# Foreign tiles: who adds the three late products, VectorE ahead of the matmul or TensorE in PSUM

## The edit

VectorE's function `sum_rest`, which added the three late products of a tile into `rest`, goes, with its buffer and its calls. TensorE now multiplies the strict triangle with each late product itself and accumulates the three in PSUM: six matmuls of 512 columns for a tile instead of two (in the first foreign tile instead of four). It waits for GpSimd's products directly. The sum and its result are the same up to rounding.

```diff
--- before.py
+++ after.py
@@ -225,7 +225,6 @@
         upto = [c2.take(KV) for _ in range(2)]
 
         odd = [tern_w[:].rearrange("p b n -> p (b n)"), xT[1][:], place_room]
-        rest = c2.take(KV)
         single = [c2.take(KV), sb("single_b", [P, KV])[:]]
         kmax = cw.take(1)
         kmin = cw.take(1)
@@ -1150,14 +1149,11 @@
                         ge(pe, s("prod_done"), 2 * (g - 1) + h + 1)
                         mm(bank[:, h, :], tri, upto[t % 2][:, at], start=True, stop=False)
 
-                    pe.wait_ge(s("rest_done"), t - NO + 1)
-                    later = [rest] if t > NO else [rest, product_at(t, WANT - 1)]
-                    for i, products in enumerate(later):
-                        if t == NO and i:
-                            pe.wait_ge(s("place_done"), LATE)
+                    for w in range(1, WANT):
+                        pe.wait_ge(s("place_done"), LATE * (t - NO) + BLOCK - WANT + 1 - EARLY + w)
                         for h, at in enumerate(halves):
-                            t_ = mm(bank[:, h, :], before, products[:, at], start=False, stop=(i == len(later) - 1))
-                            if i == len(later) - 1:
+                            t_ = mm(bank[:, h, :], before, product_at(t, w)[:, at], start=False, stop=(w == WANT - 1))
+                            if w == WANT - 1:
                                 t_.then_inc(s("window_ps"), 1)
                     return
                 for h, at in enumerate(halves):
@@ -1611,19 +1607,6 @@
                         link(more)
                 more.then_inc(s("upto_done"), 1)
 
-            def sum_rest(t):
-
-                dve.wait_ge(s("place_done"), LATE * (t - NO + 1) - 1)
-
-                ge(dve, s("window_ps"), 2 * (CH * (t - 1) + 1) if t > NO else 0)
-                two = v_.tensor_tensor(rest, product_at(t, 1), product_at(t, 2), ALU.add)
-                if t == NO:
-                    two.then_inc(s("rest_done"), 1)
-                    return
-                link(two)
-                dve.wait_ge(s("place_done"), LATE * (t - NO + 1))
-                v_.tensor_tensor(rest, rest, product_at(t, 3), ALU.add).then_inc(s("rest_done"), 1)
-
             def heads(ap):
                 return ap.rearrange("p (g d) -> p g d", d=HS)
 
@@ -1858,12 +1841,8 @@
                         sum_early()
                     if t == 1 and c == 2:
                         sum_upto(NO)
-                    if t == 1 and c == CH - 1:
-                        sum_rest(NO)
                     if NO <= t < NF - 1 and c == 1:
                         sum_upto(t + 1)
-                    if NO <= t < NF - 1 and c == 2:
-                        sum_rest(t + 1)
                     if c == CH - 1:
                         if t + 3 < NF:
                             key_max(batch_of(t + 3))
```

## What the kernel has to compute

```python
q = softmax(q, axis=-1) * Hs ** (-0.5)
k_exp = exp(k - max(k, axis=2, keepdims=True))
k_exp_cumsum = cumsum(k_exp, axis=2)
kv_outer = einsum('bhtc,bhtd->bhtcd', k_exp, v)
kv_cumsum = cumsum(kv_outer, axis=2)            # running sum over the tokens
kv = kv_cumsum / (k_exp_cumsum[..., None] + 1e-09)
xo = einsum('bhtc,bhtcd->bhtd', q, kv)
out = xo @ W_out.T
```

## The kernel as it stood

| | before |
|---|---|
| time, median of 3 (lowest, highest) | 603.29 us (602.4, 603.54) |
| span of the profiled execution, slowest core | 601.4 us |
| busy: TensorE, VectorE, ScalarE, GpSimd | 494.9, 496.2, 265.0, 358.3 us |
| chain that ended last: TensorE, VectorE, issue | 36%, 36%, 16% |

### Its profile

One profiled execution on the slowest core, in us unless ns is written; L12 is line 12 of the kernel. 1 busy time (PEld: TensorE's weight loads), 2 busy tenths in 40 slices (PEclk: granted clock), 3 DMA queues, 4 the chain that ended last, 5 costly groups with the idle time before them and its releaser, 6 DMA issues.

```text
span 601.4 us, 6866 instructions; the slowest of 8 cores (595.9 to 601.4 us)
## 1 busy us (share of the span) xinstructions
PE 494.9 (82%) x2126; PEld 333.3 (55%) x2126; DVE 496.2 (83%) x672; ACT 265.0 (44%) x438; POOL 358.3 (60%) x322
## 2 busy tenths in 40 slices
PE   5787778558575949487999999989889998989697
PEld 3454446335243525244776777666657655756475
DVE  0699899999999999999668977878778688888743
ACT  0353415133231515133354556545245743535796
POOL 3349779995929687772045666747756643656100
PEclk8989888779688988979999999989899997989999
DMA  8610101001010100010000000000000000000001
GB/s 232 222 36 1 35 2 36 0 0 36 1 35 0 36 0 2 1 35 1 0 1 1 1 1 2 1 0 2 1 2 0 1 1 1 1 2 0 0 2 35
DMA packets 3076, 11.45 MB, mean 19 GB/s; under 512 B 416, under 2 KB 1008, under 8 KB 2784
## 3 DMA queue, kind: packets, MB, share of 16 engines
q1 hardware_dynamic: 2448, 9.84, 5.3%
q0 software_dynamic: 304, 0.51, 0.4%
q10 hardware_dynamic: 288, 0.66, 0.4%
HBM read 10.49 MB, written 0.52 MB: 18 GB/s over the span
## 4 chain that ended last, share of the span: by engine, by line
PE 36%; DVE 36%; issue 16%; ACT 6%; POOL 4%; DMA 1%; DVEq 0%; ACTq 0%; POOLq 0%
PE bank L1314 6%; PE bank L1315 5%; PE bank L1316 5%; DVE work L1594 3%; DVE x L1619 3%; DVE work L1657 3%; DVE work L1896 3%; DVE prod_b L1675 2%; DVE work L1905 2%; PE bank L1171 2%; PE bank L1345 2%; POOL h_lo L614 2%; DVE work L1651 2%; DVE work L1675 2%; DVE work L1576 2%
## 5 line engine op out<-in xcount | busy, mean ns | idle before, releaser
L614 POOL TENSOR_TENSOR h_lo<-work,h_hi 128x512 fp32r<-128x512 f32 x81 | 105.3, 1302 | 111.3 <-ACT h_hi L863 102.7
L937 ACT ACTIVATE work<-bank,vec 128x512 f32<-128x512 f32 x81 | 55.8, 688 | 88.3 <-PE bank L1316 87.9
L1896 DVE SCALAR_TENSOR_TENSOR work<-bank,vec,work 128x512 f32<-128x512 f32 x81 | 60.8, 750 | 28.8 <-ACT work L937 18.4
L1314 PE MATMUL bank<-t_hi,w_lo 128*128 128x512 f32 x162 | 79.9, 493 | 0.6 <-ACT work L854 0.6
L516 POOL TENSOR_TENSOR x<-work 128x1024 f32<-128x1024 f32 x26 | 57.6, 2216 | 33.4 <-ACT work L693 19.3
L1315 PE MATMUL bank<-t_lo,w_hi 128*128 128x512 f32 x162 | 65.9, 407 | 0.0
L1316 PE MATMUL bank<-t_hi,w_hi 128*128 128x512 f32 x162 | 65.7, 405 | 0.0
L516 POOL TENSOR_TENSOR work<-work 128x1024 f32<-128x1024 f32 x23 | 51.7, 2268 | 18.4 <-ACT work L693 11.4
L1905 DVE TENSOR_TENSOR work<-work,bank 128x512 f32<-128x512 f32 x72 | 49.5, 688 | 15.2 <-PE bank L1345 11.8
L863 ACT ACTIVATE h_hi<-work 128x512 fp32r<-128x512 f32 x81 | 50.6, 625 | 22.6 <-DVE work L1905 13.0
L1151 PE MATMUL bank<-x,shape_c 128*128 128x512 f32 x28 | 22.6, 954 | 34.6 <-DVE prod_b L1675 34.6
(11 more groups left out here) (327 smaller groups left out, 1193.2 us busy)
## 6 DMA issues: line engine op xcount, KB each, us to landing
xT<-in_keys_x SPq DMA_DIRECT2D x8, 512.0 KB, 3.7
x<-in_token_x SPq DMA_DIRECT2D x1, 1792.0 KB, 21.9
x<-in_w_moe SPq DMA_DIRECT2D x1, 1728.0 KB, 16.7
x<-in_token_x SPq DMA_DIRECT2D x1, 512.0 KB, 10.9
tern_w<-in_tern_w SPq DMA_DIRECT2D x1, 512.0 KB, 3.3
out<-work SPq DMA_DIRECT2D x4, 128.0 KB, 2.1
w_l<-in_w_l SPq DMA_DIRECT2D x1, 458.0 KB, 21.7
shape_c<-in_shape_c ACTq DMA_DIRECT2D x1, 384.0 KB, 11.5
```

The costliest lines, as they stand in the source:

```text
L614: pl.tensor_tensor(h_lo[v % DEEP][:], hid[v % DEEP], h_hi[v % DEEP][:].bitcast(F32), ALU.subtract).then_inc(s("h_lo_done"), 1)
L937: a.activation(silu[v % DEEP], bank[:, v % 2, :], ACT.Silu, bias=vcol("b1", u) if u < PAIRS else vcol("sb1")).then_inc(s("silu_done"), 1)
L1314: mm(to, w_lo[:, blk, :], hi, start=start, stop=False)
L1896: v_.scalar_tensor_tensor(upb[v % DEEP], bank[:, 2 + v % 2, :], vcol("b3", u) if u < PAIRS else vcol("sb3"), silu[v % DEEP], ALU.add, ALU. ...
```

## Expected

VectorE was taken to bound the foreign stretch, busy 29.3 of 30.0 us. Additions removed, 34.9 us, less 17 us of exposed matmuls gave 18 us less, from 603.3 to 585 us, range 575 to 597.

## Timing with the edit

Change in run time: -3.4%.

The changed kernel takes 582.61 us against 602.98 us for the kernel before on the same chip: a ratio of 0.9656, 95% interval 0.9635 to 0.9677, 20.4 us less. The forecast was 585 us, 575 to 597. The two times are medians of four executions; the ratio leaves out one execution of the changed kernel, 611.58 us, in which the cores of one die had a clock of 0.82 to 0.83.

A forecast was written before the change was run, and what follows sets the result against it.

The forecast's parts named there:

- 34.9 us of additions: Foreign stretch, VectorE's own chain: removing the 13 additions that sum the late products gains at most 34.9 us, about 6 us per steady tile.
- neither gain nor loss from contention: Removed additions took 2.4 to 3.3 us each, others of that shape 1.69 us; the sum counted nothing for this difference.
- The 17 us of exposed matmuls: Between VectorE's last window of one tile and first of the next: 26 added matmuls expose 17 us over seven tiles.
- 2.3 us was forecast: Steady foreign tile: chain 4 x about 1.1 us longer, about 1.9 us regained from less TensorE idling, 2.3 us exposed.
- 1.1 us for one added matmul: TensorE's chain ahead of a tile's first window: each of four added strict-triangle matmuls costs about 1.1 us.
- the last two tiles, given up to 4 us each: Last two foreign tiles: up to 4 us of the longer matmul chain exposed, as less work hides it.
- additions less exposed matmuls: The forecast's sum for the foreign stretch: 34.9 us removed less 17 us exposed, 18 us less.
- Contention that moves: Rival: GpSimd slows VectorE's remaining additions from 1.7 to 3.3 us, 20 us in all, giving 605 us; slower had chance 0.09.
- The stretch behind the foreign tiles: The part after the foreign tiles should only move forward; no size given.

## Looking back

### Why the prediction was right

**Main cause.** VectorE set the pace of the foreign stretch, the part in which each core works through the tiles of the seven other batches, and 34.9 us of additions left its chain. The stretch took 199.1 to 199.7 us on seven of the eight cores before (201.7 us on the slowest), and takes 182.4 to 182.8 us after. On the slowest core before and one core after, that is 28.6 us less VectorE work and 9.2 us more waiting. With the additions gone and no matmul added (two of the three late products left out of the first window), the kernel took 580.7 us, where the kernel before took 604.1 us beside it: as fast as the changed kernel (582.6 us) within the intervals. So the removed additions are the gain.

**More than half of what was removed was interference.** The prediction took the additions at their traced 2.4 to 3.3 us and counted neither gain nor loss from contention. The same 13 additions with one operand in PSUM took 15.7 us in place of 34.9 us, and the kernel 588.4 us in place of 604.1 us. In the kernel before, each of the 11 additions that began beside one of GpSimd's products or sums ended 1.08 to 1.09 us after that instruction of GpSimd, on all eight cores. The Trainium skill, "SBUF — State Buffer", section "SBUF: two separate sides", says that a VectorE instruction with two SBUF inputs and a GpSimd instruction that reads SBUF hold a shared port pair in turn, each for its whole length. The trace agrees: 1.2 us with one operand from PSUM, up to 3.3 us with both in SBUF while GpSimd ran, and again 1.2 us with both in SBUF for the last tile, when GpSimd had finished its products. Taking the traced durations was right, since they hold this share; it is also why 34.9 us could be removed by work that is 15.7 us long.

**The 17 us of exposed matmuls were mis-sized.** This term of the sum was what VectorE would wait for the longer chain of matmuls. VectorE's waits for the first window of a tile (the first of its four readings of the running sums from PSUM) rose from 1.1 to 12.0 us, so 11 us, and its idle time in the whole run by 9.7 us. In a steady tile 0.3 us was exposed where 2.3 us was forecast. The mechanism was right: TensorE no longer idles 6.8 us ahead, so the triangle matmuls take 1.96 us and not 3.75 us. But the forecast took 1.1 us for one added matmul, and at the full rate it took 0.86 us, as did the two that were there already (the pair took 2.33 us before and 1.88 us after). So the chain grew by about 1.2 us; by the forecast's own prices it is 4 x 1.1 - 1.9 = 2.5 us, a little more than the 2.3 us it wrote. Of the last two tiles, given up to 4 us each, one exposed 2.3 us and the last, with nothing to hide the chain, 5.9 us.

**What the prediction did not see: the added matmuls take the place of another wait.** Without them TensorE idles behind the first window, for ScalarE's copy of the key sums (1.7 to 3.2 us in five tiles of one core), and runs the next matmuls, which form the values, at a lower rate (2.8 to 3.6 us, not 1.95 us). VectorE's waits for first and second windows were 12.0 + 1.5 us with the matmuls and 2.5 + 10.0 us without, on one core each. Filling that gap with matmuls of zeros brought the values back to 1.95 us and a steady tile from 27.6 to 26.2 us, the changed kernel's own length, on the cores whose clock was not low. So "additions less exposed matmuls" adds two terms that depend on each other: with the additions kept, the same matmuls cost about 15 us (ratio 1.0254, 1.0133 to 1.0376); with them gone, about nothing (582.6 against 580.7 us).

**Contention that moves was real but small.** VectorE's whole busy time fell by 31.7 us on the slowest cores and by 29.9 us in the median of the cores, not by 34.9 us. So 3 to 5 us came back in the operations that stayed; the additions from the buffer `single_b` went from 1.51 to 1.80 us each. The rival of the prediction, 20 us of this, did not come about.

**The clock was not the gain.** The mean granted clock of the stretch was 0.86 to 0.90 before, by core, and 0.93 to 0.94 after. Raised to 0.92 to 0.96 in the kernel before by matmuls of zeros, it brought nothing: 607.1 against 604.1 us, ratio 1.0033 (0.9993 to 1.0073). With the additions gone and no matmul added, the gain was there at a clock of 0.87 to 0.91. What the clock does change is the length of single matmuls: the two triangle matmuls took 3.75 us behind 6.8 us of idle time, at a granted clock of 0.50 (1.2 GHz), and 1.96 us behind 0.63 us, at 1.00 (2.4 GHz). The Trainium skill, "TensorE: Matmul & The Clock Gate", section "Part 1: The HAM clock gate", has an idle TensorE fall to half rate, 1.2 GHz. The trace agrees with that for the 6.8 us.

**The sum.** On the slowest core of each kernel, 34.9 us removed - 3.2 us that came back - 9.7 us more idle time = 22.0 us less span (601.4 against 579.4 us); the measured times differ by 20.4 us. The forecast was 34.9 - 17 = 18 us. It came so near partly by luck, as two of its errors cancel in part: 7 us too much for the waits, and nothing for the 3 to 5 us of contention. The stretch behind the foreign tiles mostly moved forward, as forecast: 305.6 us before, 304.0 us after on the cores shown.

Open: how much a pair of cores with a lower clock costs each version, and so whether leaving the last tile to VectorE (589.0 us with such a pair, its other six cores at 574.5 to 577.3 us) is worth anything.

### What to carry to other kernels

Read a removed operation at its traced length, interference included, but ask which wait stands next behind it: here TensorE's wait for ScalarE was hidden and took back what leaving out the matmuls gave. Work added to an engine in a gap that it must wait through anyway cost about nothing here, and kept the rate of what follows; the same work where the chain ahead was already fitted cost about 15 us. Where VectorE adds two SBUF operands beside a busy GpSimd, look for a form with one operand in PSUM: here it took 15.7 us off 604 us, though the PSUM operand of that run was not one of the sum's own.

### What the hardware showed that was not expected

- An addition of 128 x 1,024 took 1.2 us with one operand from PSUM beside a busy GpSimd, 2.4 to 3.3 us on average with both in SBUF, and 1.2 us with both in SBUF when GpSimd was done. The interference stands in the length of the instruction, not in VectorE's idle time: each slowed addition ended 1.08 to 1.09 us after the GpSimd instruction that was running when it began.
- With the additions gone and no matmul added, idle times of 1.7 to 3.2 us on one core ahead of 20 records of small matmuls were followed by 2.8 to 3.6 us for the 16 of the values, where 1.95 us is usual. In the kernel before, an idle time of 0.3 to 2.0 us in the same place left them at 1.95 us. The idle time alone does not decide it: on another core a gap of 2.7 us left them at 1.95 us too.
- Two neighbouring cores at a clock of 0.91 beside 0.95 ended 7 to 13 us later in the kernel that leaves only the last tile to VectorE. In the kernel before, cores at 0.89 to 0.90 often ended no later than the others (598.5 and 598.2 us in an execution whose last core ended at 601.4 us).
